# A wait for the gathered rows inside GpSimd's train of gathers, twice in each chunk of eleven

## The diff under test

At the fifth gather of each chunk (j = 4) and at the eleventh (j = 10) POOL waits, right behind issuing that gather, until its rows have landed. Nothing else changes. The chunks of three tiles that end each layer have no fifth gather and no wait; the first two chunks of layer 0 are issued by another loop (line 671), which isn't changed.

```diff
+REST_AFTER = (4, CH - 1)
...
                             pool.nop(nofuse=True)
                             for j in range(n):
                                 gather(CH * a + j)
+                                if j in REST_AFTER:
+                                    wait_apart(pool, s_gath[CH * a + j], gathered(l, CH * a + j, s.m))
```

## The program it belongs to

```python
agg = jax.ops.segment_sum(x[src], seg, num_segments=N_REL * N_NODES)   # seg = edge_type * N_NODES + dst
agg = agg.reshape(N_REL, N_NODES, -1)
return jnp.einsum('rnd,rde->ne', agg, W) + x @ root + bias
```

## Baseline

| | us |
|---|---|
| runs before | 4733.30, 4742.41, 4748.82 |
| median of the three | 4742.41 |
| span of the profiled execution, first to last instruction | 4717.6 |
| POOL busy in it | 2426.4 (51%) |
| PE busy in it | 2893.6 (61%) |

### One profiled run, no edit

How to read it: one execution, slowest core, us unless ns; L and a number is a source line. 1 busy time by engine, 2 the same in 40 slices (tenths; PEclk the granted TensorE clock), 3 DMA queues, 4 the chain that set the end, 5 groups by cost and what they waited for, 6 DMA issues and landing times. The chain is left out here.

```text
span 4717.6 us, 51616 instructions
## 1 busy us (share of the span) xinstructions
PE 2893.6 (61%) x16304; PEld 2587.3 (55%) x16304; DVE 1194.6 (25%) x2874; ACT 443.2 (9%) x1230; POOL 2426.4 (51%) x2564
## 2 busy tenths in 40 slices
PE   2556555555556556655656565656767666767786
PEld 2555555545555445545545464555656566666675
DVE  4222222222222122212212122323333233333322
ACT  1000000000000000000000000001111111111132
POOL 5655555555554555555555545665544444444333
PEclk8777777777777776777777777777878778778898
DMA  6333333333333222222222223323443444444576
GB/s 159 108 97 97 99 98 100 100 100 97 101 106 112 84 76 76 84 80 77 81 81 80 81 66 103 87 86 113 134 149 116 132 136 128 142 136 130 169 240 208
DMA packets 276981, 524.37 MB, mean 111 GB/s; under 512 B 60783, under 2 KB 180331, under 8 KB 276716
## 3 DMA queue, kind: packets, MB, share of 16 engines
q0 software_dynamic: 121152, 331.40, 24.3%
q1 hardware_dynamic: 154396, 190.17, 12.7%
q10 hardware_dynamic: 1296, 1.24, 0.1%
HBM read 458.71 MB, written 63.91 MB: 111 GB/s over the span
## 5 line engine op out<-in xcount | busy, mean ns | idle before, releaser
L677 POOL DMA_INDIRECT arena<-rows_dram,arena x2396 | 2273.7, 949 | 1924.7 <-ACT arena L826 1173.3
L1868 PE MATMUL bank<-arena 128*128 128x128 f32 x4836 | 921.4, 320 | 741.3 <-issue 377.2
L1868 PEld LDWEIGHTS bank<-arena 128*128 128x128 f32 x4836 | 821.1, 229 | 833.9 <-issue 509.2
L1463 DVE TENSOR_TENSOR arena<-arena,bank 128x256 f32 x807 | 339.7, 421 | 2690.7 <-remote 1766.8
L1872 PE MATMUL bank<-arena 128*128 128x128 f32 x4836 | 819.5, 309 | 122.9 <-issue 121.8
L1872 PEld LDWEIGHTS bank<-arena 128*128 128x128 f32 x4836 | 733.2, 223 | 134.2 <-issue 133.8
L1723 PE MATMUL bank<-arena 128*128 128x256 f32 x2400 | 632.6, 405 | 171.0 <-DVE zcol L1358 103.3
L1723 PEld LDWEIGHTS bank<-arena 128*128 128x128 f32 x2400 | 463.6, 206 | 236.7 <-issue 182.5
L1385 DVE TENSOR_TENSOR arena<-bank,arena 128x1408 f32<-128x1408 f32 x222 | 355.5, 1604 | 13.1 <-issue 11.6
L1788 PE MATMUL bank<-arena 128*128 128x256 f32 x576 | 203.7, 530 | 151.4 <-ACT arena L904 119.2
L1788 PEld LDWEIGHTS bank<-arena 128*128 128x128 f32 x576 | 157.0, 280 | 191.5 <-issue 157.7
(11 more groups left out here) (230 smaller groups left out, 1529.1 us busy)
## 6 DMA issues: line engine op xcount, KB each, us to landing
arena<-in_L_ffn_W_dram SPq DMA_DIRECT2D x112, 512.0 KB
arena<-in_L_ffn_W_dram SPq DMA_DIRECT2D x44, 1024.0 KB
arena<-rows_dram,arena POOLq DMA_INDIRECT x2418
xs_dram<-zslot SPq DMA_DIRECT2D x25, 1224.0 KB
arena<-xs_dram SPq DMA_DIRECT2D x56, 136.0 KB
rows_dram<-arena SPq DMA_DIRECT2D x50, 128.0 KB
arena<-in_L_gnn_weights_dram SPq DMA_DIRECT2D x6, 1024.0 KB
arena<-ys_dram SPq DMA_DIRECT2D x8, 640.0 KB, 7.8
```

What stands on the lines that cost most here:

```text
L677: nc.gpsimd.indirect_dma_start(out=gath[:, slot, :], out_offset=None, in_=rows_dram[l], in_offset=bass.IndirectOffsetOnAxis(ap=idx_ring[:, ...
L1463: nc.vector.tensor_tensor(acc, acc, edge_bank(l, s, q)[:, 0:KD * WC].rearrange("p (k r n) -> p k r n", k=KD, r=REL), ALU.add).then_inc(S[" ...
L1868: nc.tensor.matmul(edge_bank(l, s, q)[:, 0:WC], gath[:, slot, 0:P], onehot[:, slot, :], start=first, stop=last)
```

## Timing with the edit

Change in run time: -4.5%.

The changed kernel takes 4536.7 us (median of four, 4528.24 to 4546.36) against 4743.06 for the kernel before: the ratio is 0.9548, with an interval of 0.9516 to 0.958. That is 206 us less, where 330 were forecast. The profiled execution has a span of 4541.5 us, 176 less than the one before.

The account below looks back on a forecast made before the run. The prediction took PE's reports, held by POOL's gather trains, as the bound. Gains of 89 + 65 - 2 + 183 - 5 = 330 us bring 4742 to 4412 us, range 4290 to 4640.

Parts of the forecast that it names:

- half of it: Rival, 25%: reports released later or rests longer (3 us), so half the gain is left, 4577 us.
- Held reports bind the kernel before: Rounds of gathers: POOL's train holds PE's report, this DVE's add and ACT's copy, and this POOL's next train.
- nothing: Rival, 8%: DVE's waits have another cause, rests fit into POOL's 1173.3 us of waits for ACT; 4742 us.
- Trains of five and six: POOL's gathers: trains end 5.97 and 7.22 us behind their start, about where reports begin to be held.
- The line through the two releases: Behind POOL's trains: from releases 2.29 us behind 11 gathers and 4.06 behind 22, 0.52 + 0.161 for each gather.
- slower: Rival, 9%: the hold outlives the rest, release later than 2.27 us behind the fifth or sixth gather; 5140 us.
- The price of a rest: POOL: a rest is 2.27 us in place of 0.30, an extra 1.97; 434 rests, 855 us.
- POOL's pace binds: Layers 0 and 1: 33 gathers and 6 rests make 53.2 us a span; 89 and 65 us gained.
- Layer 2: Last layer: first part loses 2 us; experts' spans go from 71.7 to 60 us, 183 us gained.
- What was to stay: Start, turn of layers and tail, which have no other rests, were to keep their time.
- The 24.8 us: Sum: the median of the runs lies 24.8 us above the profiled span, added to reach the forecast time.
- The rule that spoke against the change: POOL's rests: wait late to hide about 2 us; by it alone 434 waits expose 868 us, no gain.

Follow-up runs that it names:

- the one at 0.9914: Changed kernel with both waits kept, each for the rows of the gather two before the one just issued: 4556.06 us, ratio 0.9914 to the kernel before.
- the one at 0.8875: Changed kernel with both waits kept, each for the gather before the one just issued: 4175.97 us, ratio 0.8875 to the kernel before.
- the kernel with four clears: Changed kernel with, in place of both rests, four awaited POOL clears of spare SBUF at the fifth gather: 4161.02 us, ratio 0.9069 to the kernel before.

## Review

### Why the prediction was right, and where its size failed

The time lies inside the range, 125 us above the forecast, and the sum came out otherwise in its parts: layers 0 and 1 gave 19 us where 89 + 65 were forecast, layer 2 134 where -2 + 183 were, and the stretch behind the last gather, which was to stay, 23. That the range holds is owed to its upper end, which took in the rival "half of it".

**Held reports bind the kernel before: right.** With pauses DVE's "remote" waits fall to 189.4 us and POOL's waits for ACT to 14.9; without the pause, by the same instructions, they are back at 1731.8 and 1037.7. PE's idle time shows the link that the prediction left out: while an add of one of its finished groups is over 0.5 us late, PE stands idle, in sum over the rounds of gathers, for 1214 us in the kernel before and 1194 in the one at 0.9914, but for 646 in the one at 0.8875, 334 with the rest at the fifth gather (later session) and 66 in the changed kernel. Only about a quarter of POOL's waits for ACT before falls into such a hold itself; the rest fits PE making up behind a train what it could not do beside it, though that is read from the sums and not followed wait by wait. The Trainium skill, "SBUF — State Buffer", Who interferes with whom, has it that DMA never contends with a compute engine, which was the rule behind the rival "nothing". That section is about access to SBUF, and no run here shows a matmul or an add held up there. So the runs decide against the rival, and not against the sentence: the kernels at 0.9914, without pauses, and at 0.8875, with them, differ in little else.

By what way POOL's train holds the reports no run shows. Matmul ends are modelled in the profile, so neither does it show whether the last results of a group are late or only their report. Two parts of the step were too strong. That a report is held until the train is over is true for about half: of the 220 adds before that come over 1.5 us late, 99 come while the train still runs, as the one at 2424.94 in the earlier trace rows does. And that each held report costs is not so: the kernel at 0.8875 holds adds for 1743 us in all (an add's start less the end of its group or of DVE's work before it), nearly as long as the kernel before with 1819, the rest at the fifth gather alone for 877 to 1559, the changed kernel for 309, and this last is the slowest of the three that pause.

**Trains of five and six: right.** The changed kernel has 214 trains of five gathers and 216 of six (a train ends where the next gather starts over 1 us later), and in the median an add comes 0.15 us behind its group. The line through the two releases held: 1.3 and 1.5 us were forecast behind trains of five and six, and the adds that were late came 1.45 and 1.55 us behind. So the rival "slower", which needed a release later than the rest, had no ground. The longest "remote" wait left, 14.4 us, ends at 76.7 us, at the start of layer 0, where 22 of the first 33 gathers come from the loop that was not changed.

**The price of a rest: this is the term that failed.** The prediction took 2.27 us, 1.5 to landing and 0.77 to start again. Measured over the changed kernel's trace are a median of 2.66 and a mean of 2.97. The end of the last transfer was well taken at the median (1.475), but in one rest out of ten it comes 2.84 us and more behind the issue, and the mean is 1.75. What was left out is the step from there to the report: the last event of the gather's semaphore comes 1.81 us (median) behind the end of issue, 0.34 us after the last transfer. From that event POOL needs 0.76 us to its next gather, so the 0.77 behind ACT's copy was right (2107.27 + 1.20 to 2109.25 in the kernel with four clears shows it again). In all a rest adds 2.67 in place of 1.97 us, 434 x 0.70 = 304 us more on POOL. The row of 2.48 us was nearer to the truth than the sum of two parts, but by chance, for POOL waited there for ACT's copy.

**POOL's pace binds: right, at another pace.** With 2.67 us a rest the pace is 41.4 + 6 x 2.67 = 57.4 us in place of 53.2. With each layer's own mean rest (3.04 us in layer 0, 2.75 in layer 1) it is 57.8 and 56.1; the windows show 57.5 and 55.9. The gains of 89 and 65 us in layers 0 and 1 thus became 0 and 19.5 (1389.8 less 1370.3). It is what the rival "half of it" had said of a rest of 3 us (which by the prediction's own sum makes 57.6 us a span, not the 59 that stands there), and 4536.7 lies nearer to its 4577 than to 4412.

**Layer 2: the number nearly right, by another bound.** 61.5 us a span with experts, where 60 was taken, near PE's 61.5 (49.5 us of work and 12 of holds). But holds make only 4.2 us a span in the changed kernel (309 us over 73 spans), and PE's busy time is 776.2 / 16.17 = 48.0. What fits is POOL's pace again: with layer 2's mean rest of 3.17 us it is 41.4 + 6 x 2.87 + 2.6 = 61.2. That 60 came so near is in part luck. The first part takes 59.6 where 55.8 was taken, which is the same rest.

**What was to stay.** The stretch from the last gather to the end took 249.1 us in place of 272.2. The kernel with the rests in the last layer alone has 247.2 there, the other experiments 267 to 271. Why, no run shows.

**The bookkeeping.** The 24.8 us put down to "what lies around" the span was mostly not that: the profiled execution of the changed kernel took 4543.27 us with a span of 4541.5, only 1.8 apart. The profiled execution before was thus likely a quick one of some 4719 us, and some of the 206 us between the medians is this; span against span the gain is 176.

**The rule that spoke against the change.** The Trainium skill, "DMA: Bandwidth & Descriptors", Rules for kernel authors, wants the wait on a transfer late. That an early wait exposes its cost the trace bears out: 2.67 us for each rest, where the prediction had reckoned the rule at 2. As to the result the runs do not agree: one early wait a chunk gives 0.8625 and 0.8749. Of the second wait in each chunk the rule is right: with it the ratio is 0.9548.

### What to carry to other kernels

Where an engine's reports come late in step with another engine's train of indirect DMAs, pause the train, but count the pauses: they earn something until the circle runs ahead, and each further one is paid in full by the engine that pauses (one rest a span was too few, six gave 0.9548, three 0.8625). Make each pause longer than the delay with which the reports come behind the train. Take the price of such a wait up to the report of the transfer, not to its last byte, and with its slow tenth. A wait that is added to an engine with much idle time is free only as long as that engine is not the next bound; work out its new pace first.

### What the runs showed that was not expected

- A pause has to be long enough to count. One of 1.4 us a chunk gave 0.9368, one of 2.6 us 0.8625 and 0.8749, though the short one takes less of POOL's time.
- The amount of held reports does not tell the time: adds are late by 1819 us in all before and by 1743 with both short rests, which yet gave 0.8875.
- PE's busy time rose from 2893.6 to 3287.7 us with the same matmuls, at a mean granted clock of 0.747 in place of 0.767, while the kernel became faster; the share of busy time told nothing of the gain. Nor did the clock set the time: one run of the changed kernel had a mean granted clock of 0.642 and took 4546.36 us, within 0.4% of those at 0.74 to 0.747.
